# FFN stage: sums moved off VectorE, residual add moved to GpSimd, projection split in halves, another order of the work in a step

**Profile.** One profiled execution on the slowest core, in us unless ns is written; L12 is line 12 of the kernel. 1 busy time (PEld: TensorE's weight loads), 2 busy tenths in 40 slices (PEclk: granted clock), 3 DMA queues, 4 the chain that ended last, 5 costly groups with the idle time before them and its releaser, 6 DMA issues. The chain is left out here.

```text
span 7548.2 us, 209823 instructions
## 1 busy us (share of the span) xinstructions
PE 6362.7 (84%) x81086; PEld 4856.0 (64%) x81086; DVE 6667.5 (88%) x24235; ACT 3285.2 (44%) x7061; POOL 1886.0 (25%) x2655
## 2 busy tenths in 40 slices
PE   8899999999999996277777777598989898989888
PEld 7666666666666664255555555377777777777777
DVE  2788888888888886799999999699999999999998
ACT  1556666666666664255555555222222222222222
POOL 0222323223232232344444444201101010101010
PEclk9999999999999998588888888699999999999998
DMA  6222222222222221000000000100000000000000
GB/s 220 63 56 65 54 65 60 57 69 54 61 60 57 64 54 28 3 5 5 4 5 4 5 4 5 36 9 11 9 11 9 11 9 11 9 11 9 11 10 8
DMA packets 294696, 245.45 MB, mean 33 GB/s; under 512 B 36150, under 2 KB 284249, under 8 KB 293372
## 3 DMA queue, kind: packets, MB, share of 16 engines
q1 hardware_dynamic: 293756, 232.82, 11.1%
HBM read 61.50 MB, written 13.04 MB: 10 GB/s over the span
## 5 line engine op out<-in xcount | busy, mean ns | idle before, releaser
L602 DVE TENSOR_REDUCE negmax<-S 99x4 f32<-99x788 f32 x1024 | 995.0, 972 | 191.2 <-PE S L366 187.6
L489 ACT ACTIVATE probs<-ST 99x792 f32<-99x792 f32 x1024 | 851.5, 832 | 588.2 <-PE ST L376 574.3
L1415 PE MATMUL f_IN<-f_zT,f_wd 128*128 128x256 f32 x3200 | 824.7, 405 | 0.4 <-ACT f_act L1492 0.4
L1427 PE MATMUL f_AA<-f_hotp,f_hot 64*128 64x32 bf16 x38400 | 550.4, 175 | 277.7 <-DVE f_act L1689 230.9
L1427 PEld LDWEIGHTS f_AA<-f_hotp,f_hot 64*128 64x128 bf16 x38400 | 513.4, 94 | 380.8 <-issue 362.9
L1440 PEld LDWEIGHTS f_OT<-f_wu,f_act 128*128 128x128 f32 x6400 | 731.7, 192 | 6.0 <-issue 0.9
L1440 PE MATMUL f_OT<-f_wu,f_act 128*128 128x128 f32 x6400 | 732.2, 275 | 0.8 <-issue 0.8
L1415 PEld LDWEIGHTS f_IN<-f_zT,f_wd 128*128 128x128 f32 x3200 | 594.7, 197 | 146.4 <-issue 50.5
L366 PE MATMUL S<-ks,qs 96*99 96x198 bf16 x4096 | 547.3, 256 | 148.5 <-DVE negmax L602 137.9
L901 PE MATMUL a_SC<-a_kT,a_qm 128*128 128x198 f32 (+1 forms) x1716 | 499.4, 457 | 198.1 <-ACT a_kT L979 174.6
L1492 ACT ACTIVATE f_act<-f_IN 128x512 f32<-128x512 f32 x800 | 478.0, 598 | 427.9 <-PE f_IN L1415 427.9
(11 more groups left out here) (188 smaller groups left out, 12739.1 us busy)
## 6 DMA issues: line engine op xcount, KB each, us to landing
qs<-parts SPq DMA_DIRECT2D x768, 99.0 KB, 2.2
ks<-parts SPq DMA_DIRECT2D x768, 99.0 KB, 2.2
xbuf<-x_in SPq DMA_DIRECT2D x64, 588.0 KB, 4.8
f_hx<-tokens SPq DMA_DIRECT2D x50, 128.0 KB, 3.3
f_hr<-tokens SPq DMA_DIRECT2D x50, 128.0 KB, 3.2
out<-f_hr SPq DMA_DIRECT2D x50, 128.0 KB, 1.8
qs<-mrows SPq DMA_DIRECT2D x256, 9.3 KB
tokens<-h SPq DMA_DIRECT2D x64, 49.5 KB
```

What stands on the lines that cost most here:

```text
L489: A.activation(probs[:, p].rearrange("p h k w -> p h (k w)"), ST[:, :, 0:2 * W], ACT.Exp, scale=float(HD) ** -0.5).then_inc(st_taken, 1)
L602: V.tensor_reduce(negmax[:, j, :, 2 * p:2 * p + 2].rearrange("p q h -> p h q"), S[:, :, 0:2 * W].rearrange("p h (q k) -> p h q k", q=2)[:, ...
L1415: mm = nc.tensor.matmul(IN[k % 2][:, m * STEP:m * STEP + STEP], wd[:, 2 * k + m, :], zT[:, par, :], start=True, stop=True)
L1427: mm = nc.tensor.matmul(AA[slot][c][:, t * NP:t * NP + NP], hot[64 * c:64 * c + 64, g % 2, tt // TL, :, tt % TL], hotp[64 * c:64 * c + 64, ...
```

**Old kernel.**

| | us | what to read from it |
|---|---|---|
| time, median of 3 (lowest, highest) | 7541.19 (7540.63, 7552.03) | the metric |
| profiled execution: its own time, its span | 7550.02, 7548.2 | the profile can be read as the metric |
| VectorE busy | 6667.5 (88%) | the FFN stage shows 9 tenths in nearly every slice |
| TensorE busy | 6362.7 (84%) | the FFN stage shows 8 to 9 tenths, granted clock 9 tenths |
| ScalarE busy | 3285.2 (44%) | 2 tenths in the FFN stage |
| GpSimd busy | 1886.0 (25%) | 1 tenth in the FFN stage |

**Computes.**

```python
h = h + ffn(layernorm(h))              # the part that the change touches
def ffn(x):                            # 8 heads, 64 keys a side, top 8
    q = (x @ Wq + bq).reshape(-1, 8, 128)
    q1, q2 = q[..., :64], q[..., 64:]
    s1 = einsum('bhc,hnc->bhn', q1, keys[:, 0])
    s2 = einsum('bhc,hnc->bhn', q2, keys[:, 1])
    s1t, i1 = top_k(s1, 8); s2t, i2 = top_k(s2, 8)
    all_scores = s1t[..., :, None] + s2t[..., None, :]     # 8 x 8 pairs
    all_idx    = i1[..., :, None] * 64 + i2[..., None, :]
    scores, best = top_k(all_scores, 8)
    indices = take(all_idx, best)
    inner = einsum('bd,bhkd->bhk', x, w_down[indices])
    vals = relu(inner) * softmax(scores)
    return einsum('bhk,bhkd->bd', vals, w_up[indices])
```

**Patch.**

- The row sums and the sums of squares of the layer norm are made by ScalarE (`accum_out`) in place of `bn_stats` and `bn_aggr` on VectorE; their loads and the normalisation move one step earlier (n+3).
- ScalarE copies the projection's result from PSUM into `f_res`, and GpSimd adds it to the residual; before, VectorE did both in one operation.
- The softmax's sum, reciprocal and product go from VectorE to GpSimd.
- The weighing operations take both halves at once: 8 of 1,024 elements a partition in place of 16 of 512.
- `project(n, 0)` stands at the end of step n, `project(n, 1)` in the middle of step n+1; the inner products of step n+1 follow `weights(n, 5)`, `(n, 6)` and `(n, 7)`, nine, two and five at a time.
- The small decoding operations stand between one-hot and weighing operations; the first one-hot tile of step n+1 stands ahead of the last two weighings of step n.

```diff
-        AA = [[bank(f"f_AA{s}{c}") for c in range(2)] for s in range(2)]
+        AA = [ctx.enter_context(nc.psum_tensor(f"f_AA{s}", [128, 2, 512], F32)) for s in range(2)]
...
             def project(n, par, c):
                 if c == 0:
                     upto(pe, aa_taken[0], n, aa_taken[0].per)
-                    upto(pe, half_weighed, n, 1)
-                    upto(pe, added, n, 0)
-                else:
                     upto(pe, aa_taken[1], n, aa_taken[1].per)
+                    upto(pe, out_taken, n, 0)
...
             for n, pair, par, has1, has2, behind in steps(pe):
+                weights(n, 2)
+                if has2:
+                    scores(n + 2, par, 1)
+                weights(n, 3)
                 if behind:
-                    project(n - 1, 1 - par, 0)
-                turn_cols(n, n + 1 if has1 else n)
-                if behind:
-                    inner(n, par, range(INNER[-2], INNER[-1]))
                     project(n - 1, 1 - par, 1)
-                for u in range(UNITS):
-                    weights(n, u)
-                    if has2:
-                        if u == 1:
-                            turn_z(n + 2)
-                        elif 2 <= u < 6:
-                            scores(n + 2, par, u - 2)
-                    if has1 and u >= 2:
-                        inner(n + 1, 1 - par, range(INNER[u - 2], INNER[u - 1]))
+                weights(n, 4)
+                if has2:
+                    scores(n + 2, par, 2)
+                weights(n, 5)
+                if has2:
+                    scores(n + 2, par, 3)
+                if has1:
+                    inner(n + 1, 1 - par, range(0, 9))
+                weights(n, 6)
+                if has1:
+                    inner(n + 1, 1 - par, range(9, 11))
+                weights(n, 7)
+                if has1:
+                    turn_cols(n + 1, n + 2 if has2 else n + 1)
+                    inner(n + 1, 1 - par, range(11, 16))
+                if n + 3 < NS:
+                    turn_z(n + 3)
+                if has1:
+                    weights(n + 1, 0)
+                    weights(n + 1, 1)
+                project(n, par, 0)
+                if n + 3 < NS:
+                    scores(n + 3, 1 - par, 0)
...
+            def add_squares(fr, par):
+                upto(act, nmean_done, fr, 1)
...
+                for c in range(2):
+                    last = nc.scalar.activation(junk[:, 2 + c], hx[:, par, c, :], ACT.Square, bias=nmean[:, c:c + 1],
+                                                accum_out=squares[:, c:c + 1])
...
+                if n + 3 < NS:
+                    add_squares(n + 3, 1 - par)
+                if has1:
+                    relu(n + 1, 1 - par, range(0, 11))
+                    copy_cols(n + 1, 1 - par)
...
+                sl = act_in[:, par].rearrange("p n (c t) -> p n c t", c=2)[:, :, :, t0:t0 + UNIT]
+                last = V.tensor_tensor(sl, sl, AA[slot][:].rearrange("p c (t n) -> p n c t", n=NP), ALU.mult)
+                last.then_inc(aa_taken[slot].sem, 1)
...
             for n, pair, par, has1, has2, behind in steps(dve):
...
+                hot_cols(n, par, 1)
+                hot_parts(n, par, 1)
+                hot_rows(n, par, 1)
                 weigh(n, par, 0)
                 weigh(n, par, 1)
-                hot_group(n, par, 2)
+                if has1:
+                    best_pairs(n + 1)
+                    pair_numbers(n + 1)
+                hot_cols(n, par, 2)
+                if has1:
+                    first_ranks(n + 1)
+                hot_parts(n, par, 2)
...
+                if has1:
+                    places(n + 1)
+                if has2:
+                    best_keys(n + 2, par)
                 if has1:
-                    numbers_at_ranks(fr)
-                weigh(n, par, 7, (1,))
-                if has1:
-                    add_up(fr)
-                    places(fr)
-            dve.wait_ge(hr_loaded[(NS - 1) % 2], 16 * (NS // 2))
-            add_back(NS - 1, (NS - 1) % 2)
+                    hot_cols(n + 1, 1 - par, 0)
+                    hot_parts(n + 1, 1 - par, 0)
+                    hot_rows(n + 1, 1 - par, 0)
+                weigh(n, par, 6)
+                weigh(n, par, 7)
+                if has2:
+                    key_numbers(n + 2, par, 0)
+                    key_numbers(n + 2, par, 1)
...
+            def add_back(n, par):
+                pool.wait_ge(hr_loaded[par], 16 * (n // 2 + 1))
+                upto(pool, out_taken, n, 1)
+                nc.gpsimd.tensor_tensor(hr[:, par], hr[:, par], res[:], ALU.add).then_inc(added.sem, 1)
```

More of the change, by code:

```diff
@@ L1186, in build_ffn @@
         hr = sb("f_hr", [TP, 2, 2, DIM])
-        stats = sb("f_stats", [TP, 2, 6])
-        mv = sb("f_mv", [TP, 2, 2])
+        res = sb("f_res", [TP, 2, DIM])
+        junk = sb("f_junk", [TP, 4, DIM])
+        sums = sb("f_sums", [TP, 2])
+        negone = sb("f_negone", [TP, SEG, 1])
+        squares = sb("f_squares", [TP, 2])
         rstd = sb("f_rstd", [TP, 2])
@@ L1362, in store @@
                 sp.dma_start(rows(out, n), hr[:, n % 2]).then_inc(stored[n % 2], 16)
-            load_x(0)
-            load_x(1)
+            for n in range(3):
+                load_x(n)
             for n in range(NS):
+                if n + 3 < NS:
+                    load_x(n + 3)
                 load_r(n)
-                if n + 2 < NS:
-                    load_x(n + 2)
                 if n:
@@ L1378, in turn_z @@
             def turn_z(fr):
-                if not isinstance(fr, int) or fr >= 2:
+                if fr >= 1:
+                    upto(pe, s_taken, fr - 1, 4)
+                if fr >= 2:
                     upto(pe, idx_taken, fr - 2, 2)
-                elif fr == 1:
-                    upto(pe, s_taken, 0, 4)
                 upto(pe, z_done, fr, 1)
@@ L1426, in weights @@
                         for c in range(2):
-                            mm = nc.tensor.matmul(AA[slot][c][:, t * NP:t * NP + NP], hot[64 * c:64 * c + 64, g % 2, tt // TL, :, tt % TL],
+                            mm = nc.tensor.matmul(AA[slot][:, c, t * NP:t * NP + NP], hot[64 * c:64 * c + 64, g % 2, tt // TL, :, tt % TL],
                                                   hotp[64 * c:64 * c + 64, g % 2, tt // TL, pt, :, tt % TL],
@@ L1450, in _ @@
             inner(0, 0, range(NP // 2))
+            turn_cols(0, 1)
+            turn_z(2)
+            weights(0, 0)
+            weights(0, 1)
+            scores(2, 0, 0)
             for n, pair, par, has1, has2, behind in steps(pe):
+                weights(n, 2)
+                if has2:
+                    scores(n + 2, par, 1)
+                weights(n, 3)
                 if behind:
-                    project(n - 1, 1 - par, 0)
-                turn_cols(n, n + 1 if has1 else n)
-                if behind:
-                    inner(n, par, range(INNER[-2], INNER[-1]))
                     project(n - 1, 1 - par, 1)
-                for u in range(UNITS):
-                    weights(n, u)
-                    if has2:
-                        if u == 1:
-                            turn_z(n + 2)
-                        elif 2 <= u < 6:
-                            scores(n + 2, par, u - 2)
-                    if has1 and u >= 2:
-                        inner(n + 1, 1 - par, range(INNER[u - 2], INNER[u - 1]))
-            project(NS - 1, (NS - 1) % 2, 0)
+                weights(n, 4)
[21 more added lines that the diff above has]
+                    scores(n + 3, 1 - par, 0)
             project(NS - 1, (NS - 1) % 2, 1)
@@ L1478, in normalise, with add_rows, copy_out @@
                 zz.then_inc(z_done.sem, 1)
+            def add_rows(fr, par):
+                if fr:
+                    upto(act, nmean_done, fr - 1, 1)
+                for c in range(2):
+                    last = nc.scalar.activation(junk[:, c], hx[:, par, c, :], ACT.Identity, accum_out=sums[:, c:c + 1])
+                last.then_inc(sums_done.sem, 1)
+            def add_squares(fr, par):
+                upto(act, nmean_done, fr, 1)
+                if fr:
+                    upto(act, veps_done, fr - 1, 1)
+                act.sem_inc(spare, 1)
+                for c in range(2):
+                    last = nc.scalar.activation(junk[:, 2 + c], hx[:, par, c, :], ACT.Square, bias=nmean[:, c:c + 1],
+                                                accum_out=squares[:, c:c + 1])
+                last.then_inc(squares_done.sem, 1)
+            def copy_out(n):
+                upto(act, out_ready, n, 1)
+                if n:
+                    upto(act, added, n - 1, 1)
+                nc.scalar.copy(res[:].rearrange("p c d -> p (c d)"), OT[:, 0:2 * DIM]).then_inc(out_taken.sem, 1)
             def copy_z(fr, par):
@@ L1490, in relu @@
                 for k in some:
+                    if fr >= 2 and k == 0:
+                        upto(act, out_ready, fr - 2, 1)
```

(206 more changed lines are left out.)

52 lines of the change are left out of this document (24 added, 28 removed).

**Estimate beforehand.** A ring through VectorE, TensorE and VectorE bounds the step: 25.5 + 20 + 6.9 = 52.4 us, plus up to 0.6, against 53.2. Winning 10 to 40 us, less some 5 at the ends, gave 7512 us, range 7405 to 7585.

**Outcome.** The edit hardly moved the run time (+0.18%).

The changed kernel takes 7559.12 us (median of 12 runs, 7549.38 to 7579.86) against 7546.94 us before (12 runs on the same chip, 7539.27 to 7553.37): ratio 1.0018, 95% interval 1.0010 to 1.0026. It is slower by some 12 us, 0.2%. The profiled execution took 7553.49 us with a span of 7551.7 us.

The account below looks back on a forecast made before the run.

Parts of the forecast that it names:

- a ring of VectorE, TensorE and VectorE again: In each FFN step: VectorE 25.5 us, TensorE 20 us, VectorE 6.9 us; 52.4 us, plus up to 0.6.
- 0.2 to 0.8 us won in each step, 10 to 40 us in all: Forecast gain over the FFN steps, from 53.2 us a step before to 52.4 us plus up to 0.6.
- The sum: Forecast length of one FFN step, its stretches on VectorE and TensorE added: 52.4 us, plus up to 0.6.
- Less some 5 us at the ends: At the ends of the 50 FFN steps: some 5 us lost, taken off the 10 to 40 us won.
- Shorter gaps may spare the slow restart: TensorE after its gaps in each step: shorter gaps may avoid slow restarts, tilting the time a little further down; no size.
- The rival: Three TensorE gaps a step each bring 1 us of slow work: step 54 us, kernel 7580 us; chance of slower 0.28.

**Why the prediction was wrong.**

The change made the kernel 12 us slower, 7559.12 us against 7546.94. By the traces, 49 steps won 13 us together, and the start and the end of the stage lost 20.

The main cause: the change takes some 2.5 us a step from VectorE, by its busy time from 5,000 to 7,300 us, and VectorE's idle time grows by 2.2 us a step. It lets the first one-hot group of the next step hang on decoded columns that TensorE turns only after eleven inner products and two units of weights, although they are ready 7.2 us earlier. VectorE waits 5.1 us a step there, TensorE in turn waits for the weighings behind it, and the mean step only falls from 53.23 to 52.96 us, too little to pay for the two ends. With the turn moved ahead of five of those inner products and both units, and nothing else changed, the kernel took 7333.21 us against 7559.12, with steps of 48.33 us.

- That a ring of VectorE, TensorE and VectorE again sets the step (each waits for the other's last result, once around), and that neither engine's own work does: right. The prediction summed the ring from rows of before to 52.4 us, plus up to 0.6. In the step from 6012.98 us on, its parts are 6.9 us on VectorE up to the key numbers, 25.9 us from there to the third weighing (predicted 25.5) and 19.8 us on TensorE and ScalarE (predicted 20), 52.6 in all; the mean is 52.96. One more VectorE operation of 1.20 us inside the ring cost 71 us over the kernel, the same operation in the stretch ahead of the wait 1 us.
- "0.2 to 0.8 us won in each step, 10 to 40 us in all": the size holds at its lower end, 0.27 us and 13 us. Two things put it there. The sum, which is that of an undisturbed step, was set against the mean step of before, though there too the undisturbed steps were shorter than the mean (52.4 and 53.4 us in turn, with single ones up to 56.4, and 52.3 as the shortest in both kernels). And the sum had no term for contention: GpSimd's softmax ran beside VectorE inside the ring, where the comparison of the ranks took 1.46 us in the step above, against 1.2 in the sum. With the softmax's three operations back on VectorE the kernel took 7538.93 us, 20 us less.
- "Less some 5 us at the ends": this is the step that failed. The start grew by 13 us and the end by 7 us, 20 us in all, which is more than the steps had won. At the start, the sums on ScalarE and GpSimd stand ahead of the pairs and exponentials of step 0, and the first ReLU waits for them; with that order turned round the start was 6.5 us shorter in the trace of a single run. The other 6.5 us are read from traces: 4.2 us are there already when the last scores of step 1 are copied, since the sums of step 1 now begin only after the scores of step 0, and 2.3 us are the sums of step 2, which ScalarE makes ahead of the first ReLU even in that run. At the end, both projections of the last step but one (7.4 us each at full clock) fall behind the last turn of columns, where one stood ahead of it; that is read from the order and the trace, and no run isolates it.
- "Shorter gaps may spare the slow restart": right in direction, since the granted clock from 5,000 to 7,300 us rose from 0.92 to 0.94, and too weak to tilt the result. The lower clock now falls on the projection, whose matmuls rose from a mean of 275 to 294 ns, and less on the matmuls of the scores, which fell from 768 to 665 ns. Behind one gap of 1.53 us the granted clock was 0.62 over 9 us, behind the same gap one step later 1.00 over 9.8 us.
- The rival, that the low clock comes back inside the ring and makes steps of 54 us and a kernel of 7580 us, is not what made the kernel slower. In its trace, 13 steps with a granted clock of 0.97 took 52.9 us on average and 23 steps with 0.94 took 52.8: slow TensorE work there hardly lengthens a step. In the kernel before, three steps with 0.88 took 56.4 us, but 14 with 0.94 took 53.3 and 18 with 0.93 took 52.4, so clock and length go together in part only, and whether the 13 us won have to do with the clock isn't shown.

In sum 13 us won against 20 lost is 7 us slower by the traces and 12 us by the medians. The remaining 5 us are about what single executions of the unchanged code differ by: ahead of the stage's first copy it took 4811.5 to 4817.7 us in the traces of this case. A prediction of a step of 0.3 us less needed the ends to be costed with the same care as the step.

**What to carry to other kernels.**

When two engines with fixed orders feed each other, follow the ring once around (each stretch in which an engine runs without waiting, then who releases the next) and ask of each link whether its input was ready earlier. Work taken off a stretch outside the ring buys nothing; a small producer (here five transpositions of some 0.2 us) that stands late in a busy engine's order can cost more than all the work that was moved (here 4.6 us a step against 2.5). Cost the first and the last step of a pipeline by themselves when the steady gain is a fraction of a microsecond a step.

**What the runs showed of the hardware.**

- Small GpSimd operations are dear. A power over 16 elements a partition took 3.4 us on average, while one over 2 elements took 0.72 us; reciprocal, sum and product on VectorE took 0.26, 0.28 and 0.40 us. The same GpSimd product took 0.93 us once and 2.44 us another time.
- The two engines slow each other down. The VectorE comparison of ranks took 1216 ns without GpSimd's softmax beside it and 1340 with it, the first sum of the decoding 681 and 787 ns. The Trainium skill, page "SBUF — State Buffer", section "SBUF: two separate sides", says that VectorE and GpSimd share a pair of ports as an exclusive lock, held for a whole instruction, which also covers VectorE operations with two SBUF inputs against a GpSimd operation that reads SBUF. That the slowed operations have two SBUF inputs agrees with it; so does a GpSimd product that began 0.14 us after a VectorE comparison of 2.29 us and took 2.44 us. On average the two slowed operations lost a tenth and a sixth.
- The granted clock of TensorE fell to 0.50 behind an idle time of 1.53 us, in a stretch in which it was otherwise busy, more than 1 us after it had resumed, and was back at 1.00 some 9 us after it had resumed. Behind an idle time of the same 1.53 us one step later it stayed at 1.00. With the columns turned early, hardly a gap was left and it stayed at 1.00 for the 50 us shown.
